# Product-key memory behind a graph layer: how many of head 7's four tiles are gathered, and how many are multiplied with the whole table

## What was changed

All four tiles of head 7 are now multiplied with the whole table, tiles 0 and 1 in the passes 0 to 63 of a batch and tiles 2 and 3 in the passes 64 to 127; the table is loaded twice per batch. There are 28 slots per batch instead of 30 (448 tiles gathered in all). Nearly every slot has five passes, four slots have two. Two `got` buffers take the place of three. VectorE prepares a half in slots 1 to 7 and the next batch's first half in slots 20 to 26. The attention of tiles 0 and 1 of head 7 stands in slots 15 and 16, that of tiles 2 and 3 in slots 1 and 2 of the next batch. Several hand-over copies (`x2nT_next`, `sim_next`, `rank_next`) are gone.

```diff
+GH = H - 1
 DENSE = H - 1
-BUFFERS = 3
-SLOTS = H * T - 2
-SETS = SLOTS // 2
+SLOTS = GH * T
...
-PASSES = NKEYS // 2
+HALF_PASSES = NKEYS // 2
+PASSES = 2 * HALF_PASSES
...
-THREE = (1, 0, 1, 0, 1)
-TWO = (0, 1, 0, 1, 0)
+ONE = (1, 1, 1, 1, 1)
+SIX = (2, 1, 1, 1, 1)
+FEW = (1, 1, 0, 0, 0)
 NONE = (0, 0, 0, 0, 0)
-FLUSH = 25
-PLAN = [(NONE if n >= FLUSH else TWO if n % 2 and n > 1 else THREE) for n in range(SLOTS)]
-
-OWN = {26: 0, 27: 1}
-
-PREP = 20
-SWITCH = 27
+MIDDLE = [ONE] + [FEW] * 2 + [ONE] * 12 + [FEW] * 2 + [ONE] * 11
+ENDING = [SIX] + [FEW] * 2 + [SIX] * 12 + [FEW] * 2 + [SIX] * 2 + [ONE] * 6 + [NONE] * 3
+
+OWN = {15: 0, 16: 1}
+LEFT = {1: 2, 2: 3}
+OWN_LAST = {15: 0, 16: 1, 25: 2, 26: 3}
+
+PREP = {1: 0, 0: 20}
...
-    got = [sb(f"got{i}", [P, GATHERS, 2 * D]) for i in range(BUFFERS)]
+    got = [sb(f"got{i}", [P, GATHERS, 2 * D]) for i in range(2)]
...
-                if not (first and n < BUFFERS):
-                    pool.wait_ge(combined, slot - (BUFFERS - 1))
+                if not (first and n < 2):
+                    pool.wait_ge(combined, slot - 1)
                     pool.sem_inc(held, 1)
...
                                    tab[(k // CHUNK) % 2][:, (2 * k + u) % KEYS, :],
-                                   start=(k == 0 and u == 0 and v == 0), stop=(k == PASSES - 1 and u == 1),
+                                   start=(r == 0 and u == 0 and v == 0), stop=(r == HALF_PASSES - 1 and u == 1),
                                    skip_group_check=True)
             mm.then_inc(dense_done, 1)
 
-        def passes(b, k0, count):
+        def passes(b, k0, count, first):
             for k in range(k0, k0 + count):
 
                 if k >= 2:
                     multiply(b, k - 2)
+                elif not first:
+                    multiply(b - 1, PASSES + k - 2)
                 turn(b, k)
             return k0 + count
...
-                if n % 2 == 0 and not (last and n + 4 > SLOTS):
-                    pe.wait_ge(spread_ready, slot + 4)
-                    pe.wait_ge(rows_ready, slot + 4)
-                scores(a, t, qT[buf(h)], keys)
-                k = passes(b, k, w[2])
-                k = passes(b, k, w[3])
+                if t == 2 and not (last and h == GH - 1):
+                    pe.wait_ge(spread_ready, (s + 1) * T + 2)
+                    pe.wait_ge(rows_ready, (s + 1) * T + 2)
+                if t == 0:
+                    pe.wait_ge(spread_ready, s * T + T)
+                    pe.wait_ge(rows_ready, s * T + T)
+                scores(a, t, qT[buf(h)], keyT)
+                k = passes(b, k, w[2], first)
+                k = passes(b, k, w[3], first)
...
-        def passes(b, k0, count_):
+        def passes(b, k0, count_, last):
             for k in range(k0, k0 + count_):
                 if k + 1 < PASSES:
                     weigh(b, k + 1)
+                elif not last:
+                    weigh(b + 1, 0)
             return k0 + count_
```

More of the change, by code:

```diff
@@ L67, in buf, with attend_no @@
 def buf(h):
[L69 to L78, removed]
+    return 2 if h == GH - 1 else h % 2
+def attend_no(b, n, left, first, last):
+    dense = set(OWN_LAST if last else OWN) | (set() if first else set(LEFT))
+    place = n + len([m for m in dense if m < n]) + left
+    return place if first else b * (SLOTS + T) + (place - 2)
 def program(nc, x, adj, w_msg, w_upd, bias, wqpk_t, keys_t, wq, table, dense, wo, out):
@@ L141, in program @@
     wsum = sb("wsum", [P, T])
-    rows = [sb(f"rows{i}", [P, 2 * GATHERS], U32) for i in range(3)]
-    spread = [sb(f"spread{i}", [P, 2, GATHERS, BAND]) for i in range(3)]
+    rows = [sb(f"rows{i}", [P, T * GATHERS], U32) for i in range(3)]
+    spread = [sb(f"spread{i}", [P, T, GATHERS, BAND]) for i in range(3)]
     chosen = sb("chosen", [P, 2, 2, TOPK])
@@ L299, in batch @@
             for c in range(CHUNKS):
-                if c == 2 and not first:
+                if c == 5 and not first:
                     store(b - 1)
@@ L510, in first @@
             pe.wait_ge(heads_loaded, 2 * 16)
-            front_dense(0, 0)
-            front(0, 0)
-            for t, nt in FIRST_SLOTS:
+            pe.wait_ge(xnT_copied, 2)
+            for i in range(2):
+                for t in (2 * i, 2 * i + 1):
+                    last = pe.matmul(front_ps[i][:, (t % 2) * 256:(t % 2 + 1) * 256], x2nT[:, t * P:(t + 1) * P],
+                                     w_sim[:, 0:256], start=True, stop=True)
+                last.then_inc(sim_ready, 1)
+            pe.wait_ge(sim_copied, 1)
+            pe.matmul(front_ps[0][:, :], wq_sb[:, 0:D], x2nT[:, :], start=True, stop=True).then_inc(q_ready, 1)
+            for t, nt in FIRST_TILES:
                 if t:
@@ L527, in batch @@
[L527 to L535, removed]
+                h, t = n // T, n % T
+                slot, s = b * SLOTS + n, b * GH + h
+                w = plan[n]
@@ new lines, in batch @@
+                if t == 0:
+                    if h < GH - 1:
+                        front(b, h + 1, last)
+                    elif not last:
+                        front(b + 1, 0)
+                    if h == 0:
+                        front_dense(b, 1, b * GH + 1)
+                    if h == GH - 2 and not last:
+                        pe.wait_ge(q_copied, b * GH + GH)
+                        transpose_xn(b * 2 + 3)
+                        front_dense(b + 1, 0, b * GH + (GH - 1))
+                if n == 3:
+                    query_dense(b)
@@ L579, in batch @@
-                k = passes(b, k, w[2])
-                k = passes(b, k, w[3])
-                prob_transpose(a, t)
[L582 to L585, removed]
-                project(a, h)
-                if n in OWN:
-                    tile, a = OWN[n], attend_no(b, n, 1)
-                    key_transpose(a, tile, kv_d, kv_d_copied, b * 2 + 2)
+                key_transpose(a, t, kv, kv_copied, slot + 1)
@@ new lines, in batch @@
+                k = passes(b, k, w[3], first)
+                prob_transpose(a, t)
+                k = passes(b, k, w[4], first)
+                if PREP[1] + 3 <= n <= PREP[1] + 6:
+                    add_hits(b, 1, n - PREP[1] - 3)
+                if PREP[0] + 3 <= n <= PREP[0] + 6 and not last:
+                    add_hits(b + 1, 0, n - PREP[0] - 3)
+                values(a, t, kv)
+                project(a, h)
+                tile, of = None, b
+                if n in (OWN_LAST if last else OWN):
+                    tile = (OWN_LAST if last else OWN)[n]
+                elif n in LEFT and not first:
+                    tile, of = LEFT[n], b - 1
@@ L596, in batch @@
                     project(a, DENSE)
-                if n % 2 == 1 and not (last and n + 4 >= SLOTS):
-                    move(slot + 5, 2)
+                if t in (1, 3) and not (last and h == GH - 1):
+                    move((s + 1) * T, *PAIRS[t // 2])
         schedule(pe, first, batch)
@@ L683, in raise_ @@
+            if k % HALF_PASSES == 0:
+                act.wait_ge(shift_ready, b * 2 + (half + 1))
             act.wait_ge(wide_ready, past(m - 1))
@@ L695, in take_wideT, with take_dense, passes @@
             copy(wideT[k % 2][:, :], wideT_ps[:, :]).then_inc(wideT_copied, 1)
-        def take_dense(b):
-            act.wait_ge(dense_done, b * PASSES + PASSES)
-            act.wait_ge(z_ready, b + 1)
+        def take_dense(b, half):
+            act.wait_ge(dense_done, b * PASSES + (half + 1) * HALF_PASSES)
+            act.wait_ge(z_ready, b * 2 + (half + 1))
             for v in range(2):
-                copy(kv_d[:, v, :], dense_ps[:, v * 2 * D:(v + 1) * 2 * D],
-                     scale=z_inv[:, v:v + 1]).then_inc(kv_d_copied, 1)
-        def passes(b, k0, count):
+                t = 2 * half + v
+                copy(kv_d[:, t, :], dense_ps[:, v * 2 * D:(v + 1) * 2 * D],
+                     scale=z_inv[:, t:t + 1]).then_inc(kv_d_copied, 1)
+        def passes(b, k0, count, first, last):
             for k in range(k0, k0 + count):
+                if k == HALF_PASSES + 2:
+                    take_dense(b, 0)
+                if k == 2 and not first:
+                    take_dense(b - 1, 1)
                 if k:
                     take_wideT(b, k - 1)
+                elif not first:
+                    take_wideT(b - 1, PASSES - 1)
                 if k + 2 < PASSES:
                     raise_(b, k + 2)
+                elif not last:
+                    raise_(b + 1, k + 2 - PASSES)
             return k0 + count
@@ L763, in batch @@
-                a = attend_no(b, n, 0)
-                keys = keyT_d if h == DENSE else keyT
-                k = passes(b, k, w[0])
+                h, t = n // T, n % T
+                slot, s = b * SLOTS + n, b * GH + h
+                w = plan[n]
+                if t == 0:
+                    if h < GH - 1:
+                        front(b, h + 1)
+                    elif not last:
+                        front(b + 1, 0)
+                    if h == 0:
```

(167 more changed lines are left out.)

315 lines of the change are left out of this document (138 added, 177 removed).

## The computation

```python
def _pk(x, Wq_pk, pk_keys):
    ...
    sim = jnp.einsum('pbnhd,pkhd->pbnhk', q, pk_keys)
    scores, idx = jax.lax.top_k(sim, PK_TOPK)
    idx0 = idx[0]
    idx1 = idx[1] * NUM_KEYS
    ...
    final_scores, pk_idx = jax.lax.top_k(score, FINAL_TOPK)
    final_indices = jnp.take_along_axis(index, pk_idx, axis=-1)
    final_scores = jax.nn.softmax(final_scores, axis=-1)
    return (final_scores, final_indices)
...
k = jnp.einsum('bnhk,bnhkd->bnhd', kv_scores, keys_table[ind])
v = jnp.einsum('bnhk,bnhkd->bnhd', kv_scores, values_table[ind])
sim = jnp.einsum('bihd,bjhd->bhij', q, k)
sim = jnp.where(causal, sim, neg)
attn = jax.nn.softmax(sim, axis=-1)
out = jnp.einsum('bhij,bjhd->bhid', attn, v)
out = out.transpose(0, 2, 1, 3).reshape(b, n, HEADS * DIM)
return out @ Wo
```

## The kernel as it stood

| | before |
|---|---|
| time, median of 3 runs | 9696.13 us (9695.27 to 9696.74) |
| profiled execution, its own time | 9693.92 us |
| its span | 9692.1 us |
| busy: TensorE / VectorE / ScalarE / GpSimd | 67% / 62% / 32% / 75% |
| mean granted TensorE clock | 0.782 |
| chain that ended last | GpSimd 70%, issue 23%, TensorE 4%, VectorE 2% |
| moved by DMA | 1313.08 MB |

### Profiler output for the unedited kernel

The page is one execution under the profiler, slowest core; times in us unless marked ns, Lnnn a source line. Parts: engine busy times, 40 slices in busy tenths (PEclk is TensorE's granted clock), DMA queues, the critical chain, the costliest instruction groups (busy, mean ns, idle before and its releaser), DMA issues.

```text
span 9692.1 us, 140360 instructions
## 1 busy us (share of the span) xinstructions
PE 6517.4 (67%) x39072; PEld 4518.4 (47%) x39072; DVE 5975.4 (62%) x26965; ACT 3102.4 (32%) x9075; POOL 7274.0 (75%) x7689
## 2 busy tenths in 40 slices
PE   5666766666676676766667666676666666666666
PEld 4444544444454444544444444454444444444444
DVE  6665656656566565666656666566665666656654
ACT  2323323233332333323333233332323323233232
POOL 5777777777777777777777777777777777777777
PEclk7878878788787877878778787787877878778787
DMA  4444444444444444444444444444444444444443
GB/s 123 140 134 136 146 125 140 134 136 146 129 137 133 141 141 129 140 132 138 141 133 136 134 136 141 133 136 134 140 138 133 144 131 136 137 133 140 128 138 115
DMA packets 433491, 1313.08 MB, mean 135 GB/s; under 512 B 127856, under 2 KB 145648, under 8 KB 399728
## 3 DMA queue, kind: packets, MB, share of 16 engines
q0 software_dynamic: 368640, 1007.12, 34.6%
q1 hardware_dynamic: 63984, 295.91, 8.5%
HBM read 1298.33 MB, written 4.19 MB: 134 GB/s over the span
## 4 chain that ended last, share of the span: by engine, by line
POOL 70%; issue 23%; PE 4%; DVE 2%; DMA 1%; POOLq 0%; ACT 0%; SPq 0%; DVEq 0%; ACTq 0%
POOL got L334 70%; PE comb_ps L553 2%; DMA got<-in_table,rows 1%; PE dense_ps L458 0%; PE score_ps L435 0%; PE front_ps L403 0%; DVE onehot L965 0%; DVE onehot L958 0%; DVE wide L1075 0%; PE front_ps L367 0%; PE front_ps L408 0%; DVE lifted L981 0%; PE score_ps L481 0%; DVE hits L1033 0%; PE wideT_ps L445 0%
## 5 line engine op out<-in xcount | busy, mean ns | idle before, releaser
L334 POOL DMA_INDIRECT got<-in_table,rows x7680 | 7272.1, 947 | 2401.3 <-issue 2319.5
L553 PE MATMUL comb_ps<-got,spread 128*32 128x256 f32 x15360 | 1493.2, 556 | 1409.3 <-DMA got<-in_table,rows 1408.5
L458 PE MATMUL dense_ps<-tab,wideT 128*128 128x256 f32 x8192 | 2024.8, 391 | 0.1
L458 PEld LDWEIGHTS dense_ps<-tab,wideT 128*128 128x128 f32 x8192 | 1565.8, 199 | 370.4 <-issue 163.6
L1075 DVE SCALAR_TENSOR_TENSOR wide<-const_ps,rank,expo 128x128 f32<-128x128 f32 x4096 | 1151.9, 343 | 832.4 <-PE wideT_ps L445 678.3
L553 PEld LDWEIGHTS comb_ps<-got,spread 128*32 128x32 f32 x15360 | 603.6, 152 | 2143.8 <-DMA got<-in_table,rows 1439.3
L1090 DVE CUSTOM_DVE_ANT_0 neg<-score_ps,mask 128x128 f32<-128x128 f32 (+3 forms) x512 | 251.4, 491 | 1815.5 <-PE score_ps L481 1813.0
L687 ACT ACTIVATE expo<-sim_d,shift 128x128 f32<-128x128 f32 x4096 | 1297.4, 396 | 30.5 <-issue 28.9
L607 ACT ACTIVATE kv<-comb_ps 128x256 f32<-128x256 f32 x448 | 171.4, 383 | 3038.6 <-PE comb_ps L553 3010.4
L435 PE MATMUL score_ps<-group_of,lifted 128*128 128x16 f32 x1920 | 417.7, 357 | 655.0 <-DVE lifted L981 655.0
L435 PEld LDWEIGHTS score_ps<-group_of,lifted 128*128 128x128 f32 x1920 | 395.1, 305 | 702.1 <-DVE lifted L981 675.7
(11 more groups left out here) (151 smaller groups left out, 7825.8 us busy)
## 6 DMA issues: line engine op xcount, KB each, us to landing
tab<-in_dense SPq DMA_DIRECT2D x256, 1024.0 KB
got<-in_table,rows POOLq DMA_INDIRECT x7680, 2.8
adj_i<-in_adj SPq DMA_DIRECT2D x16, 1024.0 KB, 9.6
x_in<-in_x SPq DMA_DIRECT2D x16, 256.0 KB, 5.5
out<-fin SPq DMA_DIRECT2D x16, 256.0 KB, 3.5
tab<-in_wqpk_t SPq DMA_DIRECT2D x1, 512.0 KB, 10.7
tab<-in_keys_t SPq DMA_DIRECT2D x1, 512.0 KB, 16.2
wq_sb<-in_wq SPq DMA_DIRECT2D x1, 512.0 KB, 15.2
```

The costliest lines, as they stand in the source:

```text
L334: pool.indirect_dma_start(out=got[n % BUFFERS][:, g, :], out_offset=None, in_=table, in_offset=bass.IndirectOffsetOnAxis(ap=rows[n // 2 % ...
L458: mm = pe.matmul(dense_ps[:, v * 2 * D:(v + 1) * 2 * D], wideT[k % 2][:, (2 * u + v) * P:(2 * u + v + 1) * P], tab[(k // CHUNK) % 2][:, (2 ...
L553: mm = pe.matmul(comb_ps[j * BAND:(j + 1) * BAND, 0:2 * D], spread[n // 2 % 3][:, n % 2, g, :], got[n % BUFFERS][:, g, :], start=(c == 0), ...
```

## Measured

Run time went down by 1.3%.

| | before | after |
|---|---|---|
| time, median | 9695.88 us (6 runs) | 9576.34 us (6 runs, 9557.81 to 9581.65) |
| ratio after / before | | 0.9874, 95% interval 0.9861 to 0.9886 |
| profiled execution: its time, its span | 9693.92, 9692.1 us | 9585.36, 9583.5 us |
| busy: TensorE / VectorE / ScalarE / GpSimd | 67 / 62 / 32 / 75% | 84 / 75 / 51 / 71% |
| mean granted TensorE clock | 0.782 | 0.888 |

The kernel became 1.3% faster: 120 us, where 346 us had been forecast. The last line of the table is the time from the first combining matmul of one batch to that of the next, the median over the middle batches of the traces.

The account below looks back on a forecast made before the run. The prediction took GpSimd to bound the kernel: 9696 us, less 640 for removed transfers, plus 290 for slots running over its pace, gives about 9350 us, between 9090 and 9650.

Parts of the forecast that it names:

- GpSimd's part: GpSimd's indirect transfers: 512 fewer at 1.25 us each, 40 us less per batch, 640 us in all.
- The busy times: Per batch after the change: TensorE 500 us, near 90%, as low-clock stretches without passes vanish; VectorE 455 us, 81%.
- the overrun: Slots running over GpSimd's 20 us, with two buffers instead of three: 18 us per batch, 290 us in all.
- the others: Slots without hits: each expected to run under 1 us over GpSimd's pace.
- The rival in the prediction: TensorE, VectorE and ScalarE waits around five passes don't overlap: slot 22 us instead of 20.7, 9930 us; slower given 0.14.

## Review

### Why the prediction was right in direction and wrong in size

**The main cause.** GpSimd no longer sets the time; the chain of TensorE, VectorE and ScalarE does. With half of its transfers left out the kernel before took 7951 us in a single run, so that chain needed 491.5 us per batch beneath GpSimd's 600. After the change it needs 593.9 us: with half of its transfers left out the kernel after took 9582 us instead of 9576, so GpSimd's 560 us count for nothing. Of the 40 us per batch that GpSimd gave up, 6.6 us reach the end (600.5 to 593.9), because the passes and the preparation of a second half put 102 us on the chain beside it. The start and the end hardly count: from the first batch's start to the last one's the two traces differ by 108 us, of 109 us in all.

**GpSimd's part was right.** The prediction took 1.25 us for a transfer, 560 us for a batch of 28 slots, 640 us less in all. The transfers still take 947 ns each and there are 512 fewer.

**The busy times were right.** It expected TensorE at 500 us per batch and VectorE at 455; a batch after shows 500.4 and 450.6. It also expected the granted clock to rise with fewer stretches without passes: it went from 0.782 to 0.888. But it took it that such stretches vanish; in slots 1, 2, 15 and 16 they stayed, at a granted clock of 0.67 to 0.75.

**The term that failed is the overrun.** To a floor of 560 us the prediction added 18 us per batch in which slots run over GpSimd's pace, 1 to 3 us in each slot with hits and under 1 us in the others. It measures 33.9 us (593.9 less 560). That 9576 us still lies within the stated range, up to 9650, is owed to its width and not to this sum. The missing 16 us per batch, 254 us in 16, account for the 226 us between the forecast of 9350 and the 9576 us to within 30 us. The slots with hits (operations by which VectorE prepares a half; 4 to 7 and 23 to 26) ran over by about 7 us together, just under the low end of the forecast (8 to 24). Slots 1, 2, 15 and 16 ran over by 24: 104 us for 80. There a second attention, of a tile of head 7, follows the slot's own; the two have passes at their start only, and TensorE stood idle for 34.6 us of the 104 waiting for ScalarE and VectorE. The prediction had counted these slots among "the others", at under 1 us. With the four second attentions left out on top of half of the transfers, the time fell from 9582 to 9044 us, by 538 us or 33.6 us per batch, about as much as the whole overrun: 314 us of it TensorE's work and 224 its waits. That work was dear besides, since it ran at a granted clock of 0.50 (two score matmuls took 0.79 us there, and 0.39 us at 1.00).

**It is not that one place alone.** Three quarters of VectorE's hits operations left out, on top of half of the transfers, took off 205 us. With two passes put between the steps of each second attention, and the whole computation kept, 78 us went, less than a third of what filling the idle time had promised. Most of that was not idle time: TensorE's idle time fell by 28 us and its busy time by 55, with the same matmuls at a higher granted clock (0.897 for 0.888). How the 102 us divide between the passes, the preparation and the two tiles that are no longer gathered was not measured.

**A sum that was to be had.** The waits of the kernel before showed 1408.5 us in which TensorE waited for transfers, 88 us per batch. 600.5 less 88 is about 512 us: an upper bound of the other engines' chain, as the 491.5 us measured later bear out, and only 48 us below the new floor. 64 passes of 2.17 us, 139 us of TensorE's time, could not all be expected to go into 48 us of slack and into waits. Busy shares below 90% said nothing of that, because TensorE is idle for about 89 us per batch (593.9 less 505) in waits for the other engines. The price of a second attention stood in the trace of before, too. There the attentions of tiles 0 and 1 of head 7 followed those of slots 26 and 27, without passes as well. In slot 26, from the first matmul to the work behind it, it took 5.4 us:

```profile
5427.89 0.45 PE L477 MATMUL probT_ps<-ident,kv_d 128*128 128x128 f32 x1 [0.59 <-DVEq L1107]
...
5433.31 3.64 PE L553 MATMUL comb_ps<-got,spread 128*32 128x256 f32 x32
```

In the kernel after, the same tile took 5.3 us (5762.09 to 5767.36).

On busy shares the Trainium skill, "Perfetto Trace Analysis", section "Identifying the Most-Contended Engine", says that the engine with the highest occupancy is to be optimized first. The trace before agrees: GpSimd led with 75%, and half of its transfers left out took 18% off. For the kernel after, this section of the Trainium skill tells the reader to judge TensorE's headroom by its weight loads (and by the share of peak work) rather than by matmul time. The loads stand at 65%, below VectorE's 75%, which would put VectorE first. The runs don't decide for one engine: 373 us less of VectorE's time took off 205 us, and the second attentions, 314 us of TensorE's, took off 538.

**The rival in the prediction** (22 us for a slot, 9930 us) named the right mechanism, waits between engines that don't overlap, with too high a price: a slot takes 593.9 / 28 = 21.2 us.

### What to carry to other kernels

When work moves from the engine that bounds a kernel onto the others, price both chains and take the longer; the second is the time of a stretch less the waits for the bounding engine, which bounds it from above, or what a run gives with half of that engine's work left out (here 491.5 of 600.5 us). Added work goes into the slack that is left, not into the idle share: idle time inside dependent steps is hard to fill. Here, passes put between those steps on all three engines took 5.4 us off 34.6 us of idle time. The chain of dependent steps without other work cost twice here: TensorE waited, and what it did between the waits ran at a granted clock of 0.50. Where a profile shows a wait for a buffer (587.5 us here), look at whether the engine that frees it ever waits in turn; here it waited 2.8 us, and with GpSimd's work halved, so that a full buffer always stood ready, nothing changed.

### What the runs showed of the hardware

The timeline of TensorE after, two slots (start, length, idle time before and what ended it):

```profile
5568.30 1.89 PE L436 MATMUL score_ps<-group_of,lifted 128*128 128x16 f32 x8 [3.54 <-DVE lifted L1011]
5570.12 3.65 PE L570 MATMUL comb_ps<-got,spread 128*32 128x256 f32 x32
...
5742.33 1.93 PE L570 MATMUL comb_ps<-got,spread 128*32 128x256 f32 x32
```

Combining a slot, the same 32 matmuls, took 3.65 us at a granted clock of 0.50 where TensorE had waited 3.54 us for `lifted` shortly before, and 1.93 us at a granted clock of 1.00 where it came from passes and an attention with a wait of 0.37 us. Over the whole trace the mean of one went from 556 to 448 ns while the mean granted clock went from 0.782 to 0.888, so a TensorE that stands idle for less time gave some of its load back. In the kernel before with half of the transfers left out its busy time fell by 393 us with the same matmuls. The Trainium skill, "TensorE: Matmul & The Clock Gate", section "Part 1: The HAM clock gate", has the two levels, 1.2 GHz for an idle and 2.4 GHz for a busy engine. The rows of the two slots agree with it: granted clocks of 0.50 and 1.00 are a factor of 2, and 3.65 and 1.93 us one of 1.9.
